# Order of row stores and weight loads, order of the matmuls in the weighing, and order of the stages on four engines in a one-core patch, attention and mixture kernel

## The diff under test

No stage is added or taken away. SyncE sends the rows of the first six tiles ahead of the last four weight loads. In `weigh_values` the 32 matmuls of a tile alternate between output partitions 0 to 63 and 64 to 127, where before four in a row went to the same half. The lists of stages of GpSimd, ScalarE, TensorE and VectorE up to the expert loop are permuted; of these the diff below shows the parts around the last attention tiles and the first expert tiles.

```diff
@@ SyncE
+            for t in range(FIRST):
+                rows_kept(t)
             sp.wait_ge(S["o_mm"], NT)
-            for t in range(NT):
-                if t < 4:
-                    w2_load(t)
+            for e in range(4):
+                w2_load(e)
+            for t in range(FIRST, NT):
                 rows_kept(t)
@@ TensorE, weigh_values
-                for hg in range(4):
-                    c = hg % 2 * 2 + hg // 2
-                    for j in range(4):
-                        col = hg // 2 * P + 32 * j
+                for half in range(2):
+                    for n in range(8):
+                        j, hg = n // 2, 2 * half + n % 2
+                        c = hg % 2 * 2 + half
+                        col = half * P + 32 * j
                         mm = pe.matmul(ps[64 * (hg % 2):64 * (hg % 2) + 64, 5, col:col + 32],
                                        vbd[t % 2][:, j * 256 + hg * 64:j * 256 + hg * 64 + 64],
                                        pT[:, c * P + 32 * j:c * P + 32 * j + 32], start=True, stop=True)
@@ GpSimd, end of the list
-            scale_g1(7); shift_be1(7); dispatch(4); give_back(0); give_back(1); give_back(2); dispatch(5)
-            dispatch(6); give_back(3); dispatch(7)
+            dispatch(1); shift_be1(7); dispatch(2); dispatch(3); dispatch(4); give_back(0); dispatch(5)
+            give_back(1); dispatch(6); give_back(2); dispatch(7); give_back(3)
@@ ScalarE, around the values of tiles 6 and 7
-            values_out(6); turned_n3(7); turned_probs(5); values_out(7); weighed(5); turned_x1(4)
+            weighed(3); queries_out(5); keys_out(5); values_out(6); turned_probs(4); exponents(5); turned_x1(3)
+            turned_n3(7); weighed(4); values_out(7); turned_probs(5); queries_out(6); keys_out(6); weighed(5)
@@ TensorE, from the last attention tiles to the first expert tiles
-            scores(6); gates(5); turn_ropes(7); early_counts(); scores(7); turn_probs(6); weigh_values(6)
-            early_map(0); early_map(1); attn_out(6); turn_probs(7); weigh_values(7); attn_out(7); early_rows(0)
-            turn_x1(6); early_up(0); early_rows(1); gates(6); early_up(1); turn_x1(7); early_down(0); gates(7)
-            early_rows(2); early_down(1); late_counts(); early_rows(3); early_up(2); early_rows(4); early_up(3)
-            early_down(2); late_map(0); late_map(1); early_up(4); early_down(3); turn_weights(0)
-            turn_weights(1); early_rows(5); early_down(4); expert_bias(0); early_rows(6); early_up(5)
-            early_rows(7); expert_bias(1); early_up(6); early_down(5)
+            attn_qk(7); turn_x1(5); turn_probs(6); gates(5); weigh_values(6); turn_ropes(7); attn_out(6)
+            early_counts(); scores(7); turn_x1(6); gates(6); turn_probs(7); early_map(0); weigh_values(7)
+            early_map(1); attn_out(7); turn_x1(7); early_rows(0); gates(7); early_up(0); early_rows(1)
+            late_counts(); early_rows(2); early_up(1); early_rows(3); early_down(0); early_up(2); late_map(0)
+            early_rows(4); late_map(1); early_down(1); early_up(3); turn_weights(0); early_down(2)
+            turn_weights(1); early_rows(5); early_down(3); expert_bias(0); early_rows(6); early_up(4)
+            expert_bias(1); early_rows(7); early_up(5); early_down(4); early_up(6); early_down(5)
@@ VectorE, the same stretch, likewise permuted
...
```

More of the change, by code:

```diff
@@ L585, in _ @@
[L585 to L589, removed]
@@ L590, in _ @@
-            shift_be1(3); add_bo(6); root3(7); probabilities(5); add_bo(7); root4(4); rope_sum(6); scale_g1(4)
-            shift_be1(4); root4(5); scale_g1(5); shift_be1(5); rope_sum(7); probabilities(6); probabilities(7)
-            dispatch(0); root4(6); dispatch(1); scale_g1(6); root4(7); shift_be1(6); dispatch(2); dispatch(3)
-            scale_g1(7); shift_be1(7); dispatch(4); give_back(0); give_back(1); give_back(2); dispatch(5)
-            dispatch(6); give_back(3); dispatch(7)
+            query_squares(1); query_squares(2); query_squares(3); patch_root(4); patch_root(5); key_roots(0)
@@ new lines, in _ @@
+            query_squares(4); patch_root(6); query_squares(5); patch_root(7); query_squares(6)
+            residual_scalars(1); query_squares(7); mixed_root(0); root3(0); add_bo(0); mixed_root(1)
+            key_roots(1); eliminate(15, 12); root3(1); eliminate(11, 8); add_bo(1); mixed_root(2)
+            eliminate(7, 4); eliminate(3, 1); root3(2); solve_end(); add_bo(2); probabilities(0); mixed_root(3)
+            root3(3); add_bo(3); probabilities(1); mixed_root(4); root4(0); root3(4); rope_sum(3)
@@ new lines, in _ @@
+            probabilities(2); mixed_root(5); root4(1); add_bo(4); scale_g1(0); shift_be1(0); root3(5)
+            scale_g1(1); shift_be1(1); probabilities(3); mixed_root(6); rope_sum(4); add_bo(5); root3(6)
+            root4(2); scale_g1(2); mixed_root(7); shift_be1(2); rope_sum(5); add_bo(6); probabilities(4)
+            root3(7); root4(3); scale_g1(3); add_bo(7); shift_be1(3); probabilities(5); rope_sum(6); root4(4)
+            scale_g1(4); shift_be1(4); root4(5); probabilities(6); scale_g1(5); shift_be1(5); rope_sum(7)
@@ L595, in _ @@
+            root4(6); scale_g1(6); shift_be1(6); probabilities(7); dispatch(0); root4(7); scale_g1(7)
+            dispatch(1); shift_be1(7); dispatch(2); dispatch(3); dispatch(4); give_back(0); dispatch(5)
+            give_back(1); dispatch(6); give_back(2); dispatch(7); give_back(3)
             for t in range(EARLY + 3, SLOT_TILES):
@@ L773, in _ @@
                 turned_patches(0, q)
[L774 to L788, removed]
@@ L794, in _ @@
-            turned_x1(7); gate_exponents(); early_act(2); early_act(3); early_act(4); turned_weights(0)
-            turned_weights(1); early_act(5); early_act(6)
+            split(1); turned_patches(1, 0); columns(); turned_patches(1, 1); turned_patches(1, 2)
+            turned_patches(1, 3); turned_norm(0); turned_patches(1, 4); turned_norm(1); silu_v(0)
+            turned_patches(1, 5); rates(0); residual(0); residual(1); residual(2); silu_qk(0); turned_norm(2)
+            residual(3); silu_v(1); turned_qk(0); silu_qk(1); rates(1); turned_norm(3); silu_v(2); turned_qk(1)
@@ new lines, in _ @@
+            silu_qk(2); silu_qk(3); turned_qk(2); rates(2); turned_qk(3); silu_v(3); rates(3); turned_norm(4)
+            turned_norm(5); rates(4); silu_qk(4); rates(5); silu_qk(5); turned_qk(4); turned_qk(5)
+            turned_norm(6); rates(6); silu_qk(6); turned_qk(6); turned_norm(7); residual(4); residual(5)
+            rates(7); residual(6); residual(7); silu_qk(7); silu_v(4); squares(0); mixed_out(0); silu_v(5)
+            turned_qk(7); silu_v(6); squares(1); mixed_out(1); silu_v(7); turned_n3(0); exp_table()
@@ new lines, in _ @@
+            values_out(0); squares(2); mixed_out(2); turned_n3(1); keys_out(0); queries_out(0); values_out(1)
+            exponents(0); squares(3); mixed_out(3); turned_n3(2); values_out(2); queries_out(1); keys_out(1)
+            turned_probs(0); turned_n3(3); weighed(0); squares(4); mixed_out(4); exponents(1); values_out(3)
+            queries_out(2); keys_out(2); turned_probs(1); mixed_out(5); squares(5); weighed(1); exponents(2)
+            turned_x1(0); keys_out(3); queries_out(3); turned_probs(2); turned_n3(4); mixed_out(6); turned_x1(1)
@@ new lines, in _ @@
+            squares(6); exponents(3); values_out(4); turned_n3(5); weighed(2); queries_out(4); keys_out(4)
+            values_out(5); squares(7); mixed_out(7); turned_x1(2); turned_probs(3); turned_n3(6); exponents(4)
+            weighed(3); queries_out(5); keys_out(5); values_out(6); turned_probs(4); exponents(5); turned_x1(3)
+            turned_n3(7); weighed(4); values_out(7); turned_probs(5); queries_out(6); keys_out(6); weighed(5)
+            turned_x1(4); exponents(6); turned_x1(5); turned_probs(6); weighed(6); keys_out(7); queries_out(7)
@@ L796, in _ @@
+            turned_x1(6); exponents(7); turned_probs(7); weighed(7); turned_x1(7); gate_exponents()
+            early_act(0); early_act(1); early_act(2); early_act(3); turned_weights(0); turned_weights(1)
+            early_act(4); early_act(5); early_act(6)
             early_act(EARLY + 2)
@@ L1166, in _ @@
             pe.wait_ge(S["wT_ready"], 3)
[L1167 to L1186, removed]
@@ L1192, in _ @@
-            early_rows(2); early_down(1); late_counts(); early_rows(3); early_up(2); early_rows(4); early_up(3)
-            early_down(2); late_map(0); late_map(1); early_up(4); early_down(3); turn_weights(0)
-            turn_weights(1); early_rows(5); early_down(4); expert_bias(0); early_rows(6); early_up(5)
-            early_rows(7); expert_bias(1); early_up(6); early_down(5)
+            embed(0); turn_patches(1, 0); turn_weight_rows(); turn_patches(1, 1); embed(1); turn_patches(1, 2)
+            embed(2); turn_patches(1, 3); turn_norm(0); turn_patches(1, 4); embed(3); turn_norm(1); project_v(0)
@@ new lines, in _ @@
```

(78 more changed lines are left out.)

10 lines of the change are left out of this document (removed).

## What the kernel has to compute

```python
h = tok(x)                          # 16x16 patches of 64 images, 1024 tokens, 768 -> 256
h = h + attn1(layernorm(h))         # delta-rule attention, sequences of 16 tokens, 4 heads
h = h + ffn(layernorm(h))           # softmax attention, then a mixture of experts

# attn1, each token of a sequence in turn
pred = einsum('bhk,bhkv->bhv', kt, S)
S = S + kt[..., None] * (bt[..., None] * (vt - pred))[..., None, :]
o = einsum('bhk,bhkv->bhv', qt, S)

# ffn
attn = softmax(scores);  ao = einsum('bhqk,bhkd->bhqd', attn, v)    # 16 heads of 16
x1 = layernorm(x + ao @ Wo + bo)
topk_p, topk_i = top_k(softmax(x1 @ Wg + bg), 2)                    # 2 of 8 experts
h = gelu(x1 @ W1 + b1);  y = h @ W2 + b2                            # 256 -> 1024 -> 256
out = layernorm(x1 + sum(comb * y))
```

## Where the time went without the edit

| | before |
|---|---|
| median of 3 runs | 417.48 us |
| the profiled execution, its own time | 420.18 us |
| its span in the trace | 418.4 us |
| mean granted TensorE clock | 0.939 |
| PE busy | 371.1 us (89%) |
| DVE busy | 221.8 us (53%) |
| ACT busy | 143.3 us (34%) |
| POOL busy | 143.1 us (34%) |
| share of PE in the chain that ended last | 68% |

### Profiler output for the unedited kernel

How to read it: one execution, slowest core, us unless ns; L and a number is a source line. 1 busy time by engine, 2 the same in 40 slices (tenths; PEclk the granted TensorE clock), 3 DMA queues, 4 the chain that set the end, 5 groups by cost and what they waited for, 6 DMA issues and landing times.

```text
span 418.4 us, 7892 instructions
## 1 busy us (share of the span) xinstructions
PE 371.1 (89%) x2647; PEld 305.6 (73%) x2648; DVE 221.8 (53%) x588; ACT 143.3 (34%) x387; POOL 143.1 (34%) x189
## 2 busy tenths in 40 slices
PE   3899999968789999963579999899999999999994
PEld 2775574556567788641459987799999999999983
DVE  3542258436777878829853786423323232422596
ACT  2255417331435555342115243223233232423210
POOL 5021114146843665531244203205342432220012
PEclk9999999988989999985559999989999999999998
DMA  7996030150435557747901104301111111110332
GB/s 241 362 156 226 2 53 2 25 144 23 126 49 169 140 160 219 224 128 229 360 27 39 52 4 48 51 5 37 38 38 38 38 38 38 32 31 27 121 119 75
DMA packets 59668, 41.13 MB, mean 98 GB/s; under 512 B 35355, under 2 KB 54638, under 8 KB 59638
## 3 DMA queue, kind: packets, MB, share of 16 engines
q1 hardware_dynamic: 57462, 34.98, 29.8%
q0 software_dynamic: 2176, 5.77, 5.6%
HBM read 31.92 MB, written 8.82 MB: 97 GB/s over the span
## 4 chain that ended last, share of the span: by engine, by line
PE 68%; DVE 11%; DMA 9%; SPq 4%; issue 3%; ACT 3%; POOL 1%; DVEq 0%; POOLq 0%; ACTq 0%
PE ps L1116 16%; PE ps L1144 15%; PE ps L857 13%; PE ps L839 5%; PE ps L944 3%; PE ps L1014 3%; DMA values<-wv_a 3%; DMA sq<-mixture_x,slot_tok 2%; PE ps L933 2%; PE ps L926 1%; DMA w<-in_x 1%; PE ps L828 1%; SPq L406 1%; DMA w<-choices_y 1%; PE ps L1100 1%
## 5 line engine op out<-in xcount | busy, mean ns | idle before, releaser
L757 ACT ACTIVATE work<-ps,cols 128x128 f32<-128x128 f32 x184 | 49.9, 382 | 106.1 <-PE ps L1116 106.1
L1144 PE MATMUL ps<-w,work 128*128 x368 | 83.4, 380 | 0.6 <-DVE work L1684 0.5
L1144 PEld LDWEIGHTS ps<-w,work 128*128 128x128 f32 x368 | 68.3, 190 | 9.5 <-issue 1.1
L465 POOL TENSOR_TENSOR misc<-misc 128x1 f32<-128x1 f32 (+2 forms) x40 | 28.4, 714 | 77.1 <-DVE misc L1255 36.9
L576 POOL DMA_INDIRECT choices_y<-work,slot_row x21 | 21.0, 999 | 76.4 <-DVE work L1684 62.1
L1116 PE MATMUL ps<-xgT,work 128*128 128x128 f32 x352 | 41.2, 275 | 0.2 <-issue 0.2
L1116 PEld LDWEIGHTS ps<-xgT,work 128*128 128x128 f32 x352 | 40.8, 192 | 0.7 <-issue 0.3
L1116 PE MATMUL ps<-xgT,wqk_a 128*128 128x128 f32 x192 | 39.0, 286 | 1.2 <-DVE wv_a L1651 1.0
L1672 DVE COPY xgT<-ps 128x256 f32<-128x256 f32 x23 | 9.7, 423 | 57.1 <-PE ps L1100 56.9
L1116 PE MATMUL ps<-xgT,wv_a 128*128 128x128 f32 x192 | 38.6, 284 | 0.0
L568 POOL DMA_INDIRECT sq<-mixture_x,slot_tok x23 | 23.7, 1030 | 41.6 <-PE ps L1100 35.0
(11 more groups left out here) (261 smaller groups left out, 640.1 us busy)
## 6 DMA issues: line engine op xcount, KB each, us to landing
w<-in_L_ffn_W SPq DMA_DIRECT2D x16, 1024.0 KB, 7.8
w<-in_x SPq DMA_DIRECT2D x6, 512.0 KB, 7.4
choices_y<-w SPq DMA_DIRECT2D x1, 2048.0 KB
w<-choices_y SPq DMA_DIRECT2D x8, 256.0 KB, 4.9
values<-wv_a SPq DMA_DIRECT2D x32, 32.0 KB, 4.0
work<-values SPq DMA_DIRECT2D x32, 32.0 KB, 2.5
mixture_x<-x SPq DMA_DIRECT2D x8, 128.0 KB, 7.8
out<-w SPq DMA_DIRECT2D x8, 128.0 KB, 1.7
```

What stands on the lines that cost most here:

```text
L465: pool.tensor_tensor(dst, src, negh[:, 0:n], ALU.pow).then_inc(S[sem], 1)
L757: last = act.activation(gT[u][:, f * P:(f + 1) * P], bank(2 * u + f // 4, f % 4 * P, f % 4 * P + P), ACT.Gelu, bias=cols[:, ds(e * FC + (B ...
L1144: mm = pe.matmul(bank(7 if last else 4, 0, D), gT[u][:, f * P:(f + 1) * P], w2[:, ds(e * (FC * D) + f * D, D)], start=(f == 0), stop=(f == ...
```

## Measured

Run time went up by 1.9%.

| | before | after |
|---|---|---|
| median, same chip | 418.3 us (4 runs) | 425.12 us (4 runs, 424.94 to 426.25) |
| ratio to before | 1 | 1.019, 95% interval 1.015 to 1.023 |
| profiled execution, its span | 418.4 us | 425.30 us, 423.5 us |
| PE busy | 371.1 us | 371.1 us |
| mean granted clock | 0.939 | 0.935 |

What follows compares the result with a forecast made beforehand. TensorE and the stages its fixed list waits for were taken to set the attention's end, with the expert loop behind it full and unchanged; 3.3 + 3 + 2 + 2 - 2 = 8.3 us gained, so 409.2 us, range 401 to 417.

Steps and rivals of the forecast that it cites:

- Alternating the halves in the weighing: Attention, TensorE: overlapping matmuls save 0.35 us for each of six tiles and 0.6 for two at half clock, 3.3 us.
- ScalarE's wait for the store of the attention values: Attention's end: 4.79 us on the chain; more work between the stores of tiles 6 and 7 gains 3 us.
- Shorter holes in the attention give clock back: 180 to 220 us, TensorE: of 13.83 us busy at half clock, perhaps 2 us go.
- The gather of a late expert tile: At 259 us: a 9.57 us gather on the chain, now issued ahead of a return of results, gains 2 us.
- The counts for the late tiles ahead of the second expert tile: Before the second expert tile: they can hold TensorE for VectorE's routing, a loss of 2 us.
- Sending the rows of the first six tiles ahead of the last four weight loads: First gather: brings little, as the gather was ready before TensorE was.
- The way to 422 us: Six row stores hold the last 4 MB of weights back some 10 us: gain lost plus 5 us; slower 0.12.

## Review

### Why the prediction was wrong

The prediction took the holes and matmuls saved in the attention as time gained by the whole kernel and put nothing for what the first expert tile waits for. The main cause of the slowdown is the new order of the last stretch of the four lists, from the early routing to the first expert tiles. With that stretch in the old order and all else changed the kernel took 0.995 times the time of the one before (0.991 to 1.000; the medians are 418.15 and 418.24 us); with it in the new order and the attention ahead of it in the old, 1.030 times (1.025 to 1.036); with both new, 1.019.

In the profiled executions, the output projection of the last attention tile (tile 7) began 4.5 us earlier (210.96 against 215.44 us), but from there to the end it took 212.5 us instead of 203.0. Of these 9.6 us, 6.0 lie before the first up projection, the first matmul of an expert tile, which began 9.1 us after that output projection and not 3.1; 5.2 lie in the first two up projections, mainly a hole of 2.2 us, and 6.26 and 4.86 us where they had taken 4.71 and 3.81, as the clock stood at its half level of 1.2 GHz for longer (granted clock 0.78 from 220 to 240 us against 0.99). Some 1.6 us come back behind them, where by the lists the gate of tile 7 and the late counts were already done. 9.6 less 4.5 is the 5.1 us between the spans. The 4.5 us are partly chance: in four executions whose lists are the same up to there, that output projection began between 209.83 and 215.44 us. What lies behind it repeats: with the old last stretch the first up projection began 3.1 us after it in all four traces, with the new one and the gate in its place 8.4 to 9.1 us in all three. From the end of the second up projection to the end of the span these seven took 188.9 to 191.7 us.

What makes the first up projection late has two parts. TensorE's new list puts the transpose and the gate of tile 7 (the small matmul that scores its tokens for the experts) ahead of it, though it needs neither; this wait alone, put into the old lists, made the kernel 1.012 times as long (1.006 to 1.017) as before, where the same lists without it gave 1.000. And VectorE's new list does tile 6's residual, normalisation and gate scores and two tiles' weight copies ahead of the numbers of the tokens that the first gather fetches, so that these come at 214.2 us, 3 us after the output projection began, and not at 208.4, 7 us before. The first gather went out at 215.25 us and landed 3.0 us later, so with the gate done later the first up projection would have begun only some 0.5 us earlier (an estimate): the two parts run side by side. With the new attention and the old order behind it, the token numbers were early again, but TensorE waited 6.71 us for VectorE's routing at 205 us, and the attention's lead was gone. How the rest of the loss divides between late tokens, copies and half clock was not separated. Taking VectorE's weight copies back alone left it at 1.020 (1.012 to 1.028). Starting the first two expert tiles ahead of the gate gave 1.028, and 1.025 with the second gather moved forward too; in this last run the second up projection ended at 226.1 us, before the kernel before had it (227.9), but the stretch behind it took 196.3 us and not 190.5: TensorE was busy for 14.95 of the 20 us from 220 to 240 us (19.69 before), with a wait of 3.83 us for a copy that VectorE had behind weight copies and late routing. What fills the rest of that stretch was not followed up.

Point by point:

- **Alternating the halves in the weighing, 3.3 us of gain.** Right in direction, a little too large. Eight tiles went from 13.4 to 10.6 us busy, a tile from 1.36 to 1.06 us at full clock and from 2.41 to 1.92 at half. That is 2.8 us. Alone in the old kernel it gave 0.996 (0.992 to 1.000), some 1.8 us. A tile saves 0.30 us at full clock, half of the 0.6 that the prediction gave for two matmuls that overlap and more than the 0.2 that it gave for a pace set by the weight loads; which of the two limits what is left was not tried. The Trainium skill, "TensorEngine Tiling (Array Packing)", Key Properties, says that different tiles of the array can load weights and multiply in parallel. By that rule two neighbours on different halves can overlap, and the trace agrees in direction. The table of the same page of the Trainium skill under Theoretical Speedup has up to 2 times for a dimension of 64. Here it was 1.28 times.
- **ScalarE's wait for the store of the attention values, 3 us of gain by more work between the last two stores.** Missed. The 4.79 us that the prediction reads as the wait are the store's own length (tile 6's values, 174.11 to 178.90 us); the wait was 3.6 us and ended ahead of the holes from 180 us on that it was to explain. In the changed kernel the store took 6.86 us and the wait 6.3. This repeats: the wait was 1.5 to 3.6 us in the five traces with the old order of the attention and 5.6 to 6.4 in the five with the new one. The new order began the last part of the store earlier, at 172.23 us, but it landed at 179.09 us, as late as before. It stands right behind two weight loads of 1 MB, issued from 169.19 us in both kernels, and from 172 to 176 us the DMA engines moved 367 GB/s before and 379 after; a store of an earlier tile's values in the changed kernel took 1.57 us at 152.11 us, and one at 159.34 us, again behind two loads, 7.23. That the loads hold the store back is argued from this and was not tried.
- **Shorter holes in the attention give clock back, 2 us, and the expert tiles begin earlier by what is saved.** The failed step. The holes from 180 to 200 us did shrink, by 4.2 us, and as many opened from 200 to 220 us; the clock stayed at half for longer, not shorter. The first up projection began 1.5 us later (220.06 against 218.57 us). The prediction stopped at the attention's end and put nothing for what the first up projection waits for, though the new list showed the gate ahead of it; that term was 6.0 us, and 5.2 us more in the first two up projections.
- **The gather of a late expert tile, held back behind a return of results, 2 us of gain by issuing it ahead of one.** Missed. The last two of these gathers were issued some 3 us earlier (250.76 and 255.78 against 253.84 and 259.22 us), but the first of the two, now itself behind a return of results, landed after 12.49 us; TensorE waited 3.2 us for it, where it had waited 1.5 for the second. The length goes with a small store: that of the choices' weights, 8 KB in some 2,000 packets of 4 bytes. Before, it was issued at 255.14 us, between the two gathers, after at 250.64, ahead of both. In the ten traces of this case a late gather issued 0.1 us behind this store took 12.0 to 12.5 us (five traces), one issued 4 to 5.5 us behind it 8.2 to 9.6, and one issued ahead of it about 3. This holds in all ten, but no run moved the store alone.
- **The counts for the late tiles ahead of the second expert tile, 2 us of loss.** The counts themselves waited for nothing; the loss of that size came from the copy of the second gather's rows, put behind a weight copy on VectorE.
- **Sending the rows of the first six tiles ahead of the last four weight loads brings little.** Right: with the old lists this and the alternating matmuls together gave 1.000 (0.995 to 1.005), and no down projection waited for the weight loads that were sent later. The way to 422 us that the prediction named went through these late loads; the slowdown came, but by the order of the lists, and not by them.

### What to carry to other kernels

In a kernel of fixed lists a gain at one point is kept only if the next consumer gets all its inputs earlier; before counting shorter holes, follow the first instruction behind the reordered stretch through each engine's list. Look above all for stages that the next phase doesn't need but that now stand ahead of it, and for small results (here token numbers) that start a gather: they belong ahead of work that merely keeps an engine busy. Changes to such lists do not add up: a wait put in alone has a price, the same wait taken out alone may have none.

### What the runs showed of the hardware

- Matmuls with 128 rows and 64 weight columns on 32 moving columns cost 42 ns each in a row of four on the same output half and 33 ns alternating, at full clock; 75 and 60 ns at half.
- The same 32 matmuls of an up projection took 3.6 us at full clock (216.81 to 220.45 us with the old lists), 6.2 us in the changed kernel and 6.5 us with the gates put ahead in the old lists, where the half level still held.
- Gathers of 128 rows of 1 KB, 3.0 to 3.1 us from issue to landing in the median of those from 150 to 262 us, took 9.57 and 12.49 us when issued 4.1 and 0.1 us behind a store of 4-byte packets.
- A store of 32 KB took 1.57 us at one place and 6.86 and 7.23 us right behind two loads of 1 MB on the same queue.
- Repeated executions of one kernel on one chip spread over 0.3 to 2.4% here (the kernel before from 415.8 to 420.4 us), so that differences below half a per cent stayed unresolved even with ten runs.
